# A two-layer cross-attention kernel: filler matmuls planned with no spare time before TensorE's next step

## What was changed

The margin that the planner leaves between the last filler and the planned start of the step behind it goes from 150 ns to 0. FILL_TIME, the planned length of one filler, stays. By the planner's rule this makes 98 fillers in 48 waits, where it made 58 in 26. All steps, their order, buffers and loads stay as they were.

```diff
-FILL_SPARE, FILL_TIME = 150, 225
+FILL_SPARE, FILL_TIME = 0, 225
```

## What the kernel has to compute

```python
# layer 0
q, k, v = x @ Wq + bq, ctx @ Wk + bk, ctx @ Wv + bv       # 16 heads of 16
x = x + (softmax(q k^T / 4) v) @ Wo + bo
x = x + gelu(x @ W1 + b1) @ W2 + b2                        # 256 -> 1024 -> 256
# layer 1
h = ln1(x); q, k, v = ...                                  # rope on q and k
x = x + (softmax(causal(q k^T)) v) @ sa_wo + sa_bo         # 512 x 512, 16 heads
h = ln2(x); q = h @ ca_wq + ca_bq; k, v = ctx @ ...        # rope on q and k
x = x + (softmax(q k^T) v) @ ca_wo + ca_bo
x = x + gelu(ln3(x) @ fc1_w + fc1_b) @ fc2_w + fc2_b
```

## The kernel as it stood

| | before |
|---|---|
| three runs, median | 193.23 us (192.75 to 194.01) |
| the profiled execution's own time | 193.82 us |
| its span, slowest of eight cores (core 6) | 192.1 us (cores 189.3 to 192.1) |
| busy: TensorE, its weight loads | 180.3 us (94%), 147.0 us (77%) |
| busy: VectorE, ScalarE, GpSimd | 131.3, 96.7, 68.5 us |
| chain that ended last, by engine | PE 67%, DVE 13%, ACT 7%, DMA 6%, issue 3%, POOL 2% |
| granted TensorE clock, 40 slices of 4.8 us | full but for the 16th and 17th slice (72 to 82 us), 0.7 and 0.5 |

### Its profile

How to read it: one execution, slowest core, us unless ns; L and a number is a source line. 1 busy time by engine, 2 the same in 40 slices (tenths; PEclk the granted TensorE clock), 3 DMA queues, 4 the chain that set the end, 5 groups by cost and what they waited for, 6 DMA issues and landing times.

```text
span 192.1 us, 4942 instructions; the slowest of 8 cores (189.3 to 192.1 us)
## 1 busy us (share of the span) xinstructions
PE 180.3 (94%) x1966; PEld 147.0 (77%) x1966; DVE 131.3 (68%) x391; ACT 96.7 (50%) x206; POOL 68.5 (36%) x105
## 2 busy tenths in 40 slices
PE   6979989999999989999999999998999999999993
PEld 3579766799999977679756544767876887999992
DVE  6276959455457888789778867745995884767621
ACT  2365666784546064534853653594215408727350
POOL 8037618413071037655740213072523240221131
PEclk9999999999999997599999999999999999999999
DMA  3899980000000188000000000000000000000101
GB/s 101 189 302 308 276 296 2 3 0 5 0 0 3 40 182 215 5 2 0 3 3 0 0 3 2 3 0 5 0 3 0 3 0 3 0 5 0 55 0 55
DMA packets 6472, 9.96 MB, mean 52 GB/s; under 512 B 1329, under 2 KB 2737, under 8 KB 6450
## 3 DMA queue, kind: packets, MB, share of 16 engines
q1 hardware_dynamic: 6450, 9.65, 17.8%
HBM read 9.13 MB, written 0.52 MB: 50 GB/s over the span
## 4 chain that ended last, share of the span: by engine, by line
PE 67%; DVE 13%; ACT 7%; DMA 6%; issue 3%; POOL 2%; SPq 1%; DVEq 0%; POOLq 0%
PE bank L847 57%; DVE masked L1459 5%; DMA stream<-in_x 3%; DMA up_w_whole<-in_w 3%; ACT probs L1213 2%; PE bank L940 2%; PE bank L1009 2%; PE bank L1107 2%; ACT turned_hi L1179 2%; DVE tops L1446 1%; PE bank L951 1%; PE bank L1044 1%; ACT cprobs L1203 1%; SPq L620 1%; DVE feed L1331 1%
## 5 line engine op out<-in xcount | busy, mean ns | idle before, releaser
L1459 DVE CUSTOM_DVE_ANT_0 masked<-bank,mask 128x128 f32<-128x128 f32 (+3 forms) x64 | 27.6, 484 | 7.2 <-PE bank L847 7.1
L1213 ACT ACTIVATE probs<-bank 128x384 f32<-128x384 f32 (+1 forms) x48 | 21.3, 541 | 15.8 <-PE bank L847 15.8
L1639 POOL TENSOR_TENSOR hid_lo<-gelu,hid_hi 128x256 fp32r<-128x256 f32 x14 | 10.7, 765 | 45.8 <-DVE hid_hi L1510 37.1
L1237 ACT ACTIVATE gelu<-bank,cols 128x256 f32<-128x256 f32 x32 | 15.0, 476 | 21.2 <-PE bank L847 21.1
L1644 POOL TENSOR_SCALAR_AFFINE_SELECT probs<-probs 128x256 f32<-128x256 f32 x32 | 14.4, 473 | 30.3 <-ACT probs L1213 30.3
L847 PE MATMUL bank<-ident 128*128 128x128 f32 x116 | 20.0, 303 | 0.2 <-DVE tops L1459 0.2
L847 PEld LDWEIGHTS bank<-ident 128*128 128x128 f32 x116 | 16.1, 204 | 5.1 <-DVE tops L1459 1.9
L847 PE MATMUL bank<-turned_hi,up_w_hi 128*128 128x256 f32 x64 | 18.8, 294 | 0.2 <-DVE turned_lo L1346 0.2
L847 PE MATMUL bank<-down_w_hi,hid_hi 128*128 128x256 f32 x64 | 18.6, 290 | 0.0
L847 PE MATMUL bank<-turned_hi,up_w_lo 128*128 128x256 f32 x64 | 18.1, 283 | 0.0
L847 PE MATMUL bank<-turned_lo,up_w_hi 128*128 128x256 f32 x64 | 18.1, 283 | 0.0
(11 more groups left out here) (166 smaller groups left out, 469.4 us busy)
## 6 DMA issues: line engine op xcount, KB each, us to landing
down_w_whole<-in_w SPq DMA_DIRECT2D x8, 256.0 KB, 5.9
up_w_whole<-in_w SPq DMA_DIRECT2D x8, 256.0 KB, 6.1
rows_bc<-in_rows SPq DMA_DIRECT2D x1, 896.0 KB, 9.9
ctx_ck<-in_ck SPq DMA_DIRECT2D x2, 256.0 KB, 6.5
stream<-in_x SPq DMA_DIRECT2D x2, 256.0 KB, 5.3
wq_whole<-in_wq SPq DMA_DIRECT2D x2, 256.0 KB, 7.3
wo_whole<-in_wo SPq DMA_DIRECT2D x2, 256.0 KB, 8.1
ctx_cv<-in_cv SPq DMA_DIRECT2D x2, 256.0 KB, 10.9
```

The costliest lines, as they stand in the source:

```text
L1213: last = nc.scalar.activation(probs[unit("probs", step)][:, 0:width], banks_of(("score", h, g, b))[j][:, 0:width], ACT.Exp, scale=SCALE)
L1237: last = nc.scalar.activation(into[:], src[:, 0:TH], ACT.Gelu_apprx_tanh, bias=col("b11" if l else "b10", c))
L1459: last = nc.vector.tensor_tensor_reduce(masked[:, n % 2, 0:n_keys], banks_of(("peak", h, g, i))[j][:, 0:n_keys], mask[:, 512 - n_keys:], 1 ...
L1639: last = nc.gpsimd.tensor_tensor(hid[u][1][:], gelu[u][:], hid[u][0][:].bitcast(F32), ALU.subtract)
```

## Forecast, written ahead of the run

The prediction saw no single engine bounding the kernel outside start and end; the chain of waits was 67% TensorE, taking turns with its partners. It summed 193.2 + 1.3 - 0.5 = 194.0 us, between 192.1 and 197.2.

## Measured

New time over old: 1.0167, so slower.

The kernel after the change took 196.41 us (median of 4 runs, 195.45 to 198.22) against 193.62 us before (4 runs). The ratio is 1.0167, with a 95% interval of 1.0105 to 1.0229: slower by 1.7%.

A forecast was written before the change was run, and what follows sets the result against it.

The forecast's parts named there:

- 8.8 us of TensorE time: Forty added identity matmuls, eighteen in waits that had some and 22 in empty waits, at about 0.22 us each.
- a seventh of the 8.8 us as delay on the path: Most added filler time falls where TensorE would stand; an estimated seventh delays the path, +1.3 us.
- sit exactly where the plan has TensorE waiting for another engine: Premise on all fillers: they stand only in planned TensorE waits, so only one still running when data arrives matters.
- one filled wait behind which TensorE still stood for 0.93 us: Ahead of kstack: after two fillers TensorE still waited 0.93 us, given as evidence that waits absorb most added filler time.
- has nothing left for a plan that is late by 0.1 or 0.2 us: At the planned start behind a filler: without the 150 ns margin, a plan late by 0.1 or 0.2 us is not covered.
- I credit 0.5 us: Clock dips around 72 to 82 us, not on every core: more fillers would lift the clock, gaining 0.5 us.
- Everywhere else the clock is at its upper level already and fillers can give nothing.: Outside the dips around 72 to 82 us the clock is already at its upper level, so no gain from fillers.
- The bound of 0.8 us from the clock: Were every clock dip gone, the slowest core would gain 0.8 us: 192.1 us against 191.3 at the full clock.
- The sum, 194.0 us,: Whole kernel: 193.2 us plus 1.3 of delay minus 0.5 from the clock gives 194.0 us.
- the single likeliest class (within 1%): Outcome within 1% of before, chance 0.54, against 0.36 for slower and 0.10 for faster by over 1%.

## Afterwards

### Why the prediction had the direction right and its main term too small

The kernel became slower by 1.67%, 196.41 against 193.62 us. The main cause: of the 40 added filler matmuls (products of the identity that the planner puts where it has TensorE waiting), 29 went where the plan has no room for them, 17 of them into waits that don't exist at all. The planner's filler rule leaves out 100 to 260 ns that the planner itself gives TensorE for a change of tile shape and for a start after standing idle. The old margin of 150 ns kept most of those false waits empty; at a margin of 0 a matmul went into each, and most of them moved the real work behind them back. With the rule mended and the margin still at 0 the kernel took 193.73 us (ratio 1.0029, 0.9981 to 1.0077). With the 29 alone on top of the old ones it took 196.14 us (1.0139, 1.0042 to 1.0236).

- **Forty fillers are "8.8 us of TensorE time".** The count holds: the group of fillers grew from 116 to 196 records, two for each. The price of 0.22 us holds between 128-row transposes, where one filler moved the next real matmul from 0.11 to 0.33 us after the last. It is too high between products of split weights, where it was 0.14 us (0.12 to 0.26). It is too low between groups of matmuls on small tiles (weights 32 columns or 32 rows wide): there one filler moved the next group by 0.42 us (0.79 to 1.21 us from the group before). By the Trainium skill's "TensorEngine Tiling (Array Packing)", section "Key Properties", a change of tiling mode drains TensorE; the trace agrees with a cost at such places, 0.2 us beyond the plain filler.
- **"I take a seventh of the 8.8 us as delay on the path, by estimate: +1.3 us."** This is the step that failed. The distances between real matmuls grew by 6.35 us in sum, and at the median core about 3.3 us were left in the span (190.15 to 193.4 us): over a third of 8.8, not a seventh. The seventh rested on the premise that fillers "sit exactly where the plan has TensorE waiting for another engine", which is false for 17 of the forty, and on one filled wait behind which TensorE still stood for 0.93 us. That wait was on one core of eight, whose ScalarE had been held up by a late weight piece; on the other seven the real work started 0.65 us after the last, right behind the two fillers, and with no filler at all it starts after 0.42 to 0.45 us. The 22 waits that had been empty were not looked at. In 11 of them the next real matmul followed after 0.11 to 0.20 us, and TensorE did not wait. Those 22 fillers alone cost 0.76% (0.31 to 1.20%), the 18 in old waits 0.24% (-0.37 to 0.86%). The cost goes with the places: 13 other fillers, behind which no distance grew by as much as 0.13 us, gave a ratio of 1.0022 (0.9973 to 1.0072), and the remaining 27 gave 1.0136 (1.0046 to 1.0225).
- **A filler that ends at the planned start "has nothing left for a plan that is late by 0.1 or 0.2 us".** This was the reason given for a delay, and it is the smaller part. With the omission mended and true waits filled up to the planned start, 11 places got one more filler; the distances behind them grew by 1.0 us in sum, and 0.3 us of that were left over the kernel's course. So the forecast of a loss came true mainly through something that it did not name, which is in part luck.
- **From the clock, "I credit 0.5 us".** The fall below the full clock between 72 and 85 us was not in the profiled execution after the change, and cores 3 and 6, which had it, went from 0.989 and 0.982 to 1.000. Whether the added fillers did that is open. One execution of each kernel was read, core 6's fall followed its late weight piece, and it differs from run to run: a core's mean clock was below 0.995 in 55 of 320 cases (40 runs of before) and in 2 of 32 (4 runs after). Cores 3 and 6 took 193.3 and 193.0 us where they had taken 192.0 and 192.1, so any gain was covered by the delay. Cores that were at 1.000 before had nothing to gain. A gain in the device time wasn't measured apart. The bound of 0.8 us from the clock was read in one execution; in those 40 runs the slowest core was longer than the slowest core at a clock of 0.995 or more by 0.8 us at the median, but by up to 2.9 us.
- **"Everywhere else the clock is at its upper level already and fillers can give nothing."** True of the added ones, not of those in place. Without any filler the granted clock of all cores fell, to 0.930 to 0.962 on average. On the slowest core it was 0.80 from 80 to 100 us and 0.83 from 130 to 150 us, and the kernel took 197.55 us (1.0199, 1.0112 to 1.0286). So the 58 old fillers hold the clock, and more of them find it already held. The Trainium skill's "TensorE: Matmul & The Clock Gate", section "What's actually happening", says that the gate follows how busy TensorE has been; by that, the trace agrees: TensorE was busy for 5.41 of the 10 us from 70 us without fillers, at a mean of 0.71, and 9.56 us after the change, at 1.00.
- **The sum, 194.0 us,** was 2.4 us low: 0.8 us more than before was forecast and 2.8 us more measured. The range up to 197.2 us held the result; the single likeliest class (within 1%) didn't.

### What to carry to other kernels

Before filling a planned wait, look in the trace whether the engine waits there at all: if the real instructions on both sides already follow each other without a wait, what is put between them delays the work behind. Look on every core: a wait on one of eight may be a late load there. A margin in a planner may be covering for a term that another line leaves out; before taking it away, compare the planned idle time with each allowance that the planner itself adds. Filler matmuls can be worth their place by the clock (taking all out cost 2.0% here), but they have a price of their own (four of them cost 0.5 us in a stage at the full clock), and once the granted clock is full a further one can cost and not gain.

### What the runs showed of the hardware that was not expected

- Between two 128-row transposes a filler of 128 x 128 fp32 costs 0.22 us of TensorE, and one that moves 32 columns in place of 128 still costs 0.14 us. Between two products of split weights it was 0.14 us with 128 columns and with 32 alike.
- Between two groups of matmuls on small tiles (weights 128x32 before it, 32x128 after) the same filler costs 0.42 us, and the short one 0.33 us.
- The clock did not wait for a total standstill to fall. In the kernel without fillers TensorE ran short groups with waits of 0.3 to 1.6 us between them from 70 us on, and the spacing of the products of split weights behind them went from 0.12 to 0.21 us, near the factor of two between 2.4 and 1.2 GHz.
